# Layer 1 attention of an audio tower: Q and K in one ScalarE and one VectorE pass, K unpadded, order lists rewritten

## The edit

Q and K are now both made in the same way: ScalarE writes one rounded copy, times -1 in one block of each head and times 0 in the others (scale and bias from `neg` and `NEGB`), and VectorE adds the PSUM bank, the bias and that copy into Q or K. GpSimd takes no part in it any more, and the copy QKF is gone. K has one 128-row tile per pair of heads and no zero rows; a score product takes the 64 rows of its head, of Q as well as of K, and successive products alternate between the two heads of a pair (`unit`). The bank of a product is free only when VectorE has read it, where before ScalarE's second copy freed it. With the space that came free, ET holds 6 heads instead of 5 and the first half of the products with V comes one step later. The order lists of all four engines are rewritten; the lines shown are those around the Q and K steps of sequence 1, which on TensorE and VectorE now come after the score maxima of sequence 0 instead of among them. Elsewhere, for example, stage b of sequence 2 begins before sequence 3 has finished stage a's feed-forward part on TensorE.

```diff
@@ -47,9 +47,9 @@
 C_LANE = 7 * NT + CH * (D + 3 * E1 + 2 * E1 * E1)
 EPS_TOK = 1e-7
 
-ET_HEADS = 5
+ET_HEADS = 6
 LANES = 2
-AV_AFTER = 4
+AV_AFTER = 5
 
 ST_FREE = CH * (AV_AFTER + 1)
 LAM_HALF = 1.0 / (1.0 + 1e-7)
@@ -62,7 +62,7 @@
 SPLIT = [("k1", 512), ("e1", 512), ("qk", 8 * D), ("w1", E1 * H1)]
 
 COLS = [("bk1", 4), ("be1", 4), ("bk2", 2), ("ln_g", 1), ("ln_b", 1), ("attn_b", 1), ("qkb", 8), ("b1", 16),
-        ("qneg", 1), ("kneg", 1)]
+        ("neg", 8)]
 
 ROWS = [("tok_b", D), ("be2", D), ("next_b", D), ("vb", D), ("out_b", D), ("br", E1), ("before", E1 * E1)]
 FFW = H0 + H0 + 4 + 1
@@ -85,124 +85,123 @@
 
 ORDER = {
     "gpsimd": """
-        b0.presets a0.window b1.presets a1.window a0.split_fc1 c0.split_w1 b0.split_qk b0.qk0 b0.qk1 b0.qk2
-        b0.qk3 b1.qk0 b1.qk1 b1.qk2 b1.qk3 a2.window a3.window b2.qk0 b2.qk1 b2.qk2 b2.qk3 b3.qk0 b3.qk1
-        b3.qk2 b3.qk3
+        a1.window b1.presets b0.presets a0.window b0.split_qk a0.split_fc1 c0.split_w1 a2.window a3.window
     """.split(),
...
-        b0.qk1/k b0.qk2 b0.qk2/k b0.qk3 b0.qk3/k b0.values b1.turn1 b0.s0 b0.s0/1 b0.s1 b0.s1/1 b0.s2 b0.s2/1
-        b0.s3 b0.s3/1 b0.s4 b0.s4/1 b0.s5 b0.s5/1 b0.s6 b0.s6/1 b1.qk0 b0.s7 b0.s7/1 b0.s8 b1.qk0/k b0.s8/1
-        b0.s9 b1.qk1 b0.s9/1 b0.s10 b1.qk1/k b0.s10/1 b1.qk2 b1.qk2/k b0.s11 b0.s11/1 b1.qk3 b1.qk3/k
-        b1.values b0.maxT b1.s0 b1.s0/1 b0.st0 b0.st0/1 b0.st0/2 b1.s1 b1.s1/1 b0.st1 b1.s2 b0.st1/1 b1.s2/1
-        b0.st1/2 b1.s3 b0.st2 b0.st2/1 b1.s3/1 b0.st2/2 b1.s4 b0.st3 b1.s4/1 b0.st3/1 b1.s5 b0.st3/2 b0.st4
...
+        b0.s3/1 b0.s4 b0.s4/1 b0.s5 b0.s5/1 b0.s6 b0.s6/1 b1.turn1 b0.s7 b0.s7/1 b0.s8 b0.s8/1 b0.s9 b0.s9/1
+        b0.s10 b0.s10/1 b0.s11 b0.s11/1 b0.maxT b1.qk0 b1.qk0/k b0.maxT/3 b1.qk1 b1.qk1/k b1.qk2 b0.st0
+        b0.st0/1 b1.qk2/k b1.qk3 b1.qk3/k b1.values b1.s0 b1.s0/1 b1.s1 b0.st0/2 b0.st1 b1.s1/1 b1.s2 b0.st1/1
+        b1.s2/1 b0.st1/2 b0.st2 b0.st2/1 b1.s3 b0.st2/2 b1.s3/1 b0.st3 b1.s4 b1.s4/1 b0.st3/1 b0.st3/2 b0.st4
...
-        b0.s3 b0.s3/1 b0.s4 b0.s4/1 b0.s5 b1.turn1 b0.s5/1 b0.s6 b0.s6/1 b0.s7 b0.s7/1 b0.s8 b0.s8/1 b0.s9
-        b0.s9/1 b0.s10 b0.s10/1 b1.qk0 b0.s11 b0.s11/1 b1.qk1 b0.maxT b1.qk2 b0.maxT/0 b0.maxT/1 b0.maxT/2
-        b0.maxT/3 b1.qk3 b1.values b1.s0 b1.s0/1 b1.s1 b1.s1/1 b1.s2 b1.s2/1 b1.s3 b1.s3/1 b1.s4 b1.s4/1 b1.s5
...
+        b0.s3 b0.s3/1 b0.s4 b0.s4/1 b0.s5 b0.s5/1 b0.s6 b0.s6/1 b0.s7 b0.s7/1 b0.s8 b0.s8/1 b0.s9 b0.s9/1
+        b0.s10 b0.s10/1 b0.s11 b0.s11/1 b0.maxT b1.bias b1.turn1 b0.maxT/0 b0.maxT/1 b0.maxT/2 b1.qk0
+        b0.maxT/3 b1.qk1 b1.qk2 b1.qk3 b1.values b1.s0 b1.s0/1 b1.s1 b1.s1/1 b1.s2 b1.s2/1 b1.s3 b1.s3/1 b1.s4
@@ -229,6 +228,11 @@
 def st_bank(i):
 
     return (1 + i) % 3 if i < ST_FREE else 1 + i % 2
+
+
+def unit(u):
+    pair, at = divmod(u, 2 * CH)
+    return 2 * pair + at % 2, at // 2
 
 
 def before_in_bank(i):
@@ -266,6 +270,7 @@
 
         GATE = sb("GATE", [128, 16])
         MAGIC = sb("MAGIC", [128, 6], I32)
+        NEGB = sb("NEGB", [128, 8])
 
         def w(name, i=0, width=D):
             lo = W_AT[name][0] + i * width
@@ -332,16 +337,15 @@
             l.gelu_n = sig("gelu_n", 1)
             l.hn_ready = sig("hn_ready", 1)
 
-            l.presets = sig("presets", 2)
+            l.presets = sig("presets", 1)
             l.dveB = sig("dveB", 29)
             l.n3_ready = sig("n3_ready", 2)
             l.n3T_mm = sig("n3T_mm", 2)
             l.xb_out = sig("xb_out", 2)
             l.xb_lo = sig("xb_lo", 1)
             l.qk_mm = sig("qk_mm", 8)
-            l.qk_full = sig("qk_full", 8)
-            l.k_out = sig("k_out", 4)
-            l.q_out = sig("q_out", 8)
+            l.qk_round = sig("qk_round", 8)
+            l.qk_out = sig("qk_out", 8)
             l.v_mm = sig("v_mm", 1)
             l.v_out = sig("v_out", 1)
             l.s1_mm = sig("s1_mm", 24)
@@ -370,7 +374,7 @@
             l.HB = buf("HB", [TP, CH, D])
             l.NBt = buf("NBt", [TP, CH, D])
 
-            l.KZ = buf("KZ", [128, NH, NT], F32R)
+            l.K = buf("K", [128, 4, NT], F32R)
             l.V = buf("V", [TP, CH, NH, 32])
             l.M = buf("M", [TP, CH, NH, 64])
 
@@ -413,7 +417,6 @@
             l.CNT, l.XFb = l.CT[:, 0, :], l.CT[:, 1, :]
 
             with ExitStack() as only_qk:
-                l.QKF = buf_b("QKF", [128, 4, NT], F32, only_qk)
                 l.QKR = buf_b("QKR", [128, 4, NT], F32R, only_qk)
             l.ET = buf_b("ET", [128, ET_HEADS, CH, NT])
 
@@ -623,7 +627,6 @@
                 if n == 0:
 
                     yield "b.presets"
-                    g.memset(l.KZ[:, :, :].bitcast(F32), 0.0).then_inc(l.presets.sem, 1)
                     g.memset(l.V[:, :, :, HD + 1:32], 0.0)
                     g.memset(l.V[:, :, :, HD:HD + 1], 1.0)
                     g.memset(l.M[:, :, :, :], 0.0).then_inc(l.presets.sem, 1)
@@ -631,17 +634,6 @@
 
                     yield "b.split_qk"
                     split("qk", qk_split)
-                for p in range(4):
-
-                    yield f"b.qk{p}"
-                    at = 2 * (p % 2)
-                    g.wait_ge(l.qk_full.sem, l.qk_full.at(n, 2 * p + 1))
-                    gate(2 * p)
-                    g.tensor_scalar(l.QKR[:, at, :], l.QKR[:, at, :], col("qneg"), 0.0, ALU.mult,
-                                    ALU.add).then_inc(l.q_out.sem, 1)
-                    g.wait_ge(l.q_out.sem, l.q_out.at(n, 2 * p + 1))
-                    g.tensor_tensor(l.Q[:, p, :], l.QKR[:, at, :], l.QKF[:, at, :], ALU.add).then_inc(l.q_out.sem, 1)
-
             g.memset(GATE[:, :], 0.0)
             g.memset(MAGIC[:, :], 0x5F3759DF)
             for k in c_lanes:
...
 
                 return TP if k < CH - 1 else TLAST
+
+            def half(h):
+
+                return slice(64 * (h % 2), 64 * (h % 2) + 64)
 
             def pe_a(b):
                 l, n = ab_of(b)
@@ -814,10 +810,10 @@
                         if i % 2 == 1:
                             yield f"b.qk{p}/k"
                         if i >= 3:
-                            pe.wait_ge(l.qk_full.sem, l.qk_full.at(n, i - 2))
+                            pe.wait_ge(l.qk_out.sem, l.qk_out.at(n, i - 2))
                         mm3(l.P[:, (1 + i) % 3, 0:NT], ws("qk", i), (l.XHb[:, :], l.XLb[:, :])).then_inc(l.qk_mm.sem, 1)
                 yield "b.values"
-                pe.wait_ge(l.qk_full.sem, l.qk_full.at(n, 6))
+                pe.wait_ge(l.qk_out.sem, l.qk_out.at(n, 6))
                 for c in range(CH):
                     mm = pe.matmul(tm(0, l.P)[:, c, :], chunk(l.XFb, c), w("v"), start=True, stop=True)
                 mm.then_inc(l.v_mm.sem, 1)
@@ -828,24 +824,22 @@
                     for u in (2 * s, 2 * s + 1):
                         if u % 2 == 1:
                             yield f"b.s{s}/1"
-                        h, c = divmod(u, CH)
+                        h, c = unit(u)
                         if u == 0:
-                            pe.wait_ge(l.presets.sem, 2)
-                            pe.wait_ge(l.qk_full.sem, l.qk_full.through(n))
+                            pe.wait_ge(l.qk_out.sem, l.qk_out.through(n))
                         if u == 2:
                             pe.wait_ge(l.v_out.sem, l.v_out.through(n))
                         if u >= 3:
                             pe.wait_ge(l.s1_max.sem, l.s1_max.at(n, u - 2))
-                        if c == 0 and h % 2 == 0:
-                            pe.wait_ge(l.q_out.sem, l.q_out.at(n, h + 2))
-                            pe.wait_ge(l.k_out.sem, l.k_out.at(n, h // 2 + 1))
-                        pe.matmul(l.P[0:TP, (1 + u) % 3, 0:NT], chunk(l.Q[:, h // 2, :], c), l.KZ[:, h, :],
+                        r = half(h)
+                        pe.matmul(l.P[0:TP, (1 + u) % 3, 0:NT], chunk(l.Q[r, h // 2, :], c), l.K[r, h // 2, :],
                                   start=True, stop=True).then_inc(l.s1_mm.sem, 1)
 
                 yield "b.maxT"
                 pe.wait_ge(l.m_ready.sem, l.m_ready.through(n))
                 for p in range(4):
                     if p == 3:
+                        yield "b.maxT/3"
                         pe.wait_ge(l.q2_out.sem, l.q2_out.at(n, 1))
                     for c in range(CH):
                         mm = pe.transpose(chunk(l.P[:, (1 + p) % 3, :], c),
@@ -867,20 +861,22 @@
                                            start=(k == 0), stop=(k == CH - 1), skip_group_check=True)
                     mm.then_inc(l.av1_mm.sem, 1)
 
-                for h in range(NH):
-
-                    yield f"b.st{h}"
-                    for k in range(CH):
-                        if k > 0:
-                            yield f"b.st{h}/{k}"
-                        i = CH * h + k
+                for step in range(NH):
+
+                    yield f"b.st{step}"
+                    for part in range(CH):
+                        if part > 0:
+                            yield f"b.st{step}/{part}"
+                        i = CH * step + part
```

(122 more changed lines are left out.)

107 lines of the change are left out of this document (44 added, 63 removed).

## The computation

```python
def _L1_attn_ref(x, qkv_w, qkv_b, out_w, out_b):
    h = 8; b, s, d = x.shape; c = d // h
    factor = 1.0 / jnp.sqrt(c)
    qkv = (x @ qkv_w.T + qkv_b).reshape(b, s, h, 3, c)
    q, k, v = (qkv[..., 0, :], qkv[..., 1, :], qkv[..., 2, :])
    scores = jnp.einsum('bshc,bthc->bhst', q, k) * factor
    attn = jax.nn.softmax(scores, axis=-1)
    ctx = jnp.einsum('bhst,bthc->bshc', attn, v).reshape(b, s, d)
    return ctx @ out_w.T + out_b
```

## The kernel as it stood

| what | value |
|---|---|
| timed, median of 3 | 381.75 us |
| span of the profiled execution (slowest core) | 379.1 us (8 cores: 374.3 to 379.1) |
| TensorE (PE) busy | 321.5 us, 85%, 1964 matmuls |
| VectorE (DVE) busy | 264.8 us, 70% |
| ScalarE (ACT) busy | 185.2 us, 49% |
| GpSimd (POOL) busy | 62.7 us, 17% |
| chain that ended last, by engine | PE 53%, DVE 32%, ACT 7%, issue 3% |
| of it, KZ (L1335) and MX (L1351) on DVE | 4% and 4% |

### Profiler output for the unedited kernel

The page is one execution under the profiler, slowest core; times in us unless marked ns, Lnnn a source line. Parts: engine busy times, 40 slices in busy tenths (PEclk is TensorE's granted clock), DMA queues, the critical chain, the costliest instruction groups (busy, mean ns, idle before and its releaser), DMA issues.

```text
span 379.1 us, 5543 instructions; the slowest of 8 cores (374.3 to 379.1 us)
## 1 busy us (share of the span) xinstructions
PE 321.5 (85%) x1964; PEld 258.8 (68%) x1964; DVE 264.8 (70%) x881; ACT 185.2 (49%) x385; POOL 62.7 (17%) x85
## 2 busy tenths in 40 slices
...
DMA packets 3331, 7.57 MB, mean 20 GB/s; under 512 B 428, under 2 KB 2408, under 8 KB 3048
## 3 DMA queue, kind: packets, MB, share of 16 engines
...
## 4 chain that ended last, share of the span: by engine, by line
PE 53%; DVE 32%; ACT 7%; issue 3%; DMA 2%; SPq 1%; DVEq 0%; ACTq 0%
PE P L717 5%; PE PC L968 5%; PE P L842 5%; PE P L865 5%; DVE KZ L1335 4%; DVE MX L1351 4%; PE P L881 4%; PE P L656 3%; PE P L968 3%; PE P L658 3%; PE P L657 3%; DVE HC L1440 3%; DMA WS<-in_split_w 2%; PE P L727 2%; ACT ET L1087 2%
## 5 line engine op out<-in xcount | busy, mean ns | idle before, releaser
L1351 DVE TENSOR_REDUCE MX<-P 124x1 f32<-124x367 f32 x96 | 44.6, 530 | 4.0 <-PE P L842 3.9
L1087 ACT ACTIVATE ET<-P 124x372 f32<-124x372 f32 (+1 forms) x96 | 40.4, 495 | 11.1 <-PE P L881 9.9
L1116 ACT ACTIVATE G<-PC,C 128x372 f32<-128x372 f32 x48 | 27.0, 574 | 30.1 <-PE PC L658 29.8
L968 PE MATMUL PC<-W,G 128*124 128x128 f32 x288 | 37.4, 274 | 0.9 <-ACT G L1116 0.9
L842 PE MATMUL P<-KZ,Q 128*124 128x372 f32 x96 | 34.0, 421 | 3.9 <-DVE V L1342 3.5
L968 PEld LDWEIGHTS PC<-W,G 128*124 128x124 f32 x288 | 35.4, 186 | 1.9 <-ACT G L1116 1.2
L881 PE MATMUL P<-Q,KZ 128*124 128x372 f32 (+1 forms) x96 | 32.8, 391 | 2.2 <-ACT ET L1087 1.9
L583 POOL TENSOR_TENSOR GATE<-GATE 128x1 f32<-128x1 f32 x19 | 4.7, 245 | 176.6 <-ACT QKF L1068 170.8
L1067 ACT ACTIVATE QKR<-P,C 128x372 fp32r<-128x372 f32 x32 | 18.6, 581 | 19.4 <-PE P L658 13.8
L842 PEld LDWEIGHTS P<-KZ,Q 128*124 128x124 f32 x96 | 19.3, 209 | 12.0 <-DVE MX L1351 6.3
L881 PEld LDWEIGHTS P<-Q,KZ 128*124 128x124 f32 (+1 forms) x96 | 16.5, 184 | 13.7 <-ACT ET L1087 10.2
...
## 6 DMA issues: line engine op xcount, KB each, us to landing
...
```

Of the source, the lines that this page charges most:

```text
L968: mm = pe.matmul(tm((e + 1) % 2, k.PC)[:, c, :], chunk(k.G1[:, (2 * e + j) % 4, :], c), w("w2", 2 * e + j), start=(j == 0), stop=(j == 1))
L1087: s.activation(l.ET[0:rows, h % ET_HEADS, k, :], l.P[0:rows, st_bank(i), 0:NT], ACT.Exp, scale=FACTOR).then_inc(l.exp1.sem, 1)
L1116: s.activation(k.G1[:, t % 4, :], k.PC[:, bank, 0:NT], ACT.Gelu, bias=col("b1", t))\
L1351: v.tensor_reduce(l.MX[:, u // CH, u % CH:u % CH + 1], l.P[0:TP, (1 + u) % 3, 0:L], AX.X, ALU.max)\
```

## Expected

VectorE was taken to set the pace where the change acts. Savings of 4.5 (sequence 0), 2.5 (sequence 1), 3.5 (sequences 2 and 3) and 1 us (lists, ET) gave 381.75 - 11.5 = 370 us, range 361 to 378 us.

## Timing with the edit

The edit cost 1.9% of the run time.

The kernel after took 389.99 us (median of 4 runs, 386.75 to 393.39) against 381.35 us before (median of 4 runs, 380.55 to 381.95). Single executions of any kernel here can fall into a slower state and are left out wherever two kernels are compared: here that is the one of 393.39 us, and the other three have a median of 388.79 us. The ratio over them is 1.0189 (it isn't the quotient of the two medians), with a 95% interval of 1.0128 to 1.0251: slower, where 370 us had been forecast.

A forecast was written before the change was run, and what follows sets the result against it.

The forecast's parts named there:

- the value put on the half products: In the score products: 64 rows hold the same number of columns, so nothing was counted, though two heads may overlap a little.
- fewer VectorE passes: Making Q and K on VectorE: 32 full passes, about 19.3 us, replace K's 32 half passes, 22.4 us, saving 3 us.
- no contention with GpSimd: Making Q and K: without contention and the wait for GpSimd, one product per estimated 0.7 to 0.9 us.
- the new lists: In the engines' order: the rewritten lists, together with the sixth ET head, were put at 1 us saved.
- The pass of Q or K: On VectorE: one full pass was put at 604 ns, from the nearest row of the same form.
- the stretch from the first Q copy of sequence 0 to its first maximum: Start of sequence 0's attention: estimated at 9 us where it took 13.6 us, 4.5 us off the path.
- The path named for the other side: In sequence 1's Q and K order and held banks: TensorE idles more, its clock drops, all gain is lost, 386 us.
- The 6% given to a slower kernel: For the whole kernel: chance 0.06 of slower by over 0.3%, against 0.90 for faster by over 0.3%.

## Afterwards

### Why the prediction was wrong

**The main cause.** The kernel went from 381.35 to 389.99 us (388.79 us as it is compared below) because its 192 score products per core use 64 rows of the array instead of 128, and the granted TensorE clock falls in the stretches that are full of them. With the new kernel unchanged but for 128-row products (its values are then sums of two heads' scores) it took 370.06 us; with the old kernel unchanged but for 64-row products, and the same values as before, it took 406.86 us. The mean granted clock of the slowest core of each profile was 0.878 for the kernel after and 0.943 for the new kernel with 128 rows. Compared matmul by matmul on that core, up to 17.7 us of the loss are at matmuls that ran at half clock with 64 rows and at full clock with 128, and 5.2 us at matmuls that ran at full clock in both.

**The failed step: the value put on the half products.** The prediction counted the same columns per product and so nothing for the 64 rows. The duration of one product bears that out: at full clock the shortest lasts 322 ns with 64 rows and 326 ns with 128. The Trainium skill says the same for small contractions in "TensorE: Matmul & The Clock Gate", section "Why this matters for your kernels": a product over few rows takes as long as one over 128, and the gain is in running several at once. The trace agrees on both: two 64-row products of different heads took 0.43 us from the first start to the last end, as one did. But the term that was set to 0 us measured 388.79 - 370.06 = +18.7 us in the new kernel and 406.86 - 381.26 = +25.6 us in the old. Most of it came through the clock, which slows every other matmul as well: the products with V, which differ in neither pair of kernels, went from 497 to 707 ns on average in the new kernel and from 534 to 720 ns in the old. The rest came from the place of a half product among full ones: at full clock it is 0.62 us from the start of the matmul before it to the start of the one behind, where a 128-row product in the same place makes it 0.34 us. That fits the smaller part, the 5.2 us at full clock on the slowest core, which also holds any difference in waits.

**What the busy share hid.** The clock fell in stretches where TensorE was busy for 5.00 of 5.00 us. The same page of the Trainium skill, section "What's actually happening", says that the clock gate has two states, 1.2 and 2.4 GHz, and goes by how busy the engine has been lately. The two states are in the trace (0.50 and 1.00 in windows of 5 us). Busy time as the profile counts it didn't tell which came: with 64-row products the clock was 0.54 and then 0.50 at 5.00 us busy, with 128-row ones 1.00 at 4.97 and 4.52 us busy. Read as the busy time of the profile, the page's rule doesn't tell these two kernels apart, and there the measurement decides. What it is about half-row products that lowers the clock stays open: that fewer rows are in use, that two run at once, or the gap at each change of rows. Two at once fits least, since the old kernel with 64-row products, where three in a row use the same half, lost more; but no run separates these.

**The rest of the sum matched in total, not shown term by term.** The prediction expected 11.5 us from fewer VectorE passes, no contention with GpSimd and the new lists; with the rows set back to 128 the change brought 381.26 - 370.06 = 11.2 us. The pass of Q or K was put at 604 ns and took 600; the stretch from the first Q copy of sequence 0 to its first maximum was put at 9 us and took 8.4, down from 13.6 us. But the clock, for which the sum had no gain, was also higher than before: 0.943 against 0.924 on the slowest cores, or 42 against 2 x 0.076 x 379.1 = 58 us at half speed. Those 16 us less can be worth up to 8 us of the 11.2, so the close match of the totals may in part be luck. How the 11.2 us divide between the passes, the order lists and the clock wasn't tried.

**The path named for the other side.** The prediction saw a lower clock as the way to 386 us, but through the order of the steps and the banks held for VectorE, which would make TensorE idle. The consequence was right and the cause wrong: with that order and those banks kept, and 128 rows, the kernel took 370.06 us at a mean clock of 0.943. The 386 us had no sum behind them either, as giving back all of 11.5 us ends at 381.75 us. The 6% given to a slower kernel were too few, since the zero rows that were to be removed were never asked what they did for the clock.
